# The first batch asked for on two queues, and one more warm-up transpose, in a macaron block

### What is the reference?

```python
def ffn(x, W_fc, W_proj):              # W_fc 512x128, W_proj 128x512
    h = jnp.square(jax.nn.relu(jnp.einsum('bsd,fd->bsf', x, W_fc)))
    y = jnp.einsum('bsf,df->bsd', h, W_proj)
    def step(mem, _):
        reset = spike_fn(mem - THRESHOLD)
        mem_new = BETA * mem + y - reset * THRESHOLD
        return (mem_new, spike_fn(mem_new - THRESHOLD))
    mem, spks = jax.lax.scan(step, jnp.zeros_like(y), None, length=5)
    return jnp.sum(spks, axis=0) / 5

def attn(x, Wk, bk, Wka, bka, Wv, bv, gamma, beta):
    h = layer_norm(x, gamma, beta)
    keys, values = h @ Wk.T + bk, h @ Wv.T + bv
    w = jnp.exp((keys @ Wka.T + bka) / sqrt(128))
    w = w / jnp.cumsum(w, axis=1)
    return jnp.cumsum(w * keys, axis=1) * values

x = x + 0.5 * ffn(_layernorm(x), W_fc, W_proj)
x = x + attn(_layernorm(x), ...)
x = x + 0.5 * ffn(_layernorm(x), W_fc, W_proj)
```

### What was edited?

The four tiles of the first batch are asked for alternately: 1 and 3 on SyncE's queue, 0 and 2 on ScalarE's. `proj_raw` moves from ScalarE's queue to SyncE's, behind tile 3 and ahead of the second batch. `fc_raw` stays on ScalarE's queue, now behind tiles 0 and 2. One transpose of the identity is added behind those of `fc_raw`.

```diff
@@ -192,7 +192,7 @@
-    WARM_UP, WARM_UP_TURN, WARM_UP_HALF, WARM_UP_FIRST = 14, 1, 3, 2
+    WARM_UP, WARM_UP_TURN, WARM_UP_HALF, WARM_UP_FIRST = 14, 2, 3, 2
@@ -348,8 +348,9 @@
         @block.sync
         def _(sp):
-            for t in range(NT):
+            for t in range(1, NT, 2):
                 sp.dma_start(x_of["first"][0][:, t, :], x_tiles[0][:, t, :]).then_inc(first_tile_loaded[t], 16)
+            sp.dma_start(proj_raw[:], w_proj.rearrange("d (c f) -> d c f", f=P)).then_inc(proj_loaded, 16)
             sp.dma_start(x_of["first"][1][:], x_tiles[1]).then_inc(x_loaded[1], 16)
@@ -454,8 +455,9 @@
         @block.scalar
         def _(act):
+            for t in range(0, NT, 2):
+                act.dma_start(x_of["first"][0][:, t, :], x_tiles[0][:, t, :]).then_inc(first_tile_loaded[t], 16)
             act.dma_start(fc_raw[:], w_fc.rearrange("(c p) d -> p c d", p=P)).then_inc(fc_loaded, 16)
-            act.dma_start(proj_raw[:], w_proj.rearrange("d (c f) -> d c f", f=P)).then_inc(proj_loaded, 16)
```

### What does the profiler show before the change?

The page is one execution under the profiler, slowest core; times in us unless marked ns, Lnnn a source line. Parts: engine busy times, 40 slices in busy tenths (PEclk is TensorE's granted clock), DMA queues, the critical chain, the costliest instruction groups (busy, mean ns, idle before and its releaser), DMA issues.

```text
span 152.5 us, 3003 instructions
## 1 busy us (share of the span) xinstructions
PE 145.6 (95%) x943; PEld 128.1 (84%) x943; DVE 126.1 (83%) x420; ACT 130.7 (86%) x254; POOL 108.8 (71%) x158
## 2 busy tenths in 40 slices
PE   5899999999999999999999999999999999999990
PEld 5789998988989898798988889789689798889790
DVE  2776288888889999999998999999979888845674
ACT  3248697999999999979999989899899997979772
POOL 1327416978999999995999999999999972350200
PEclk9999999999999999999999999999999999999999
DMA  4874000000000000000000020000020100220222
GB/s 136 259 205 140 4 2 0 0 0 4 2 0 2 2 4 0 0 0 0 4 0 0 2 69 4 2 0 0 0 73 2 52 19 0 69 73 0 69 66 72
DMA packets 10383, 5.10 MB, mean 33 GB/s; under 512 B 1152, under 2 KB 10240, under 8 KB 10368
## 3 DMA queue, kind: packets, MB, share of 16 engines
q1 hardware_dynamic: 9696, 4.40, 9.9%
q10 hardware_dynamic: 672, 0.52, 1.1%
HBM read 2.82 MB, written 2.10 MB: 32 GB/s over the span
## 4 chain that ended last, share of the span: by engine, by line
POOL 49%; PE 25%; issue 10%; DVE 6%; ACT 5%; DMA 2%; POOLq 0%; SPq 0%; DVEq 0%
POOL normed L394 11%; POOL normed_att L394 10%; PE work L961 10%; POOL rstd_att L388 8%; POOL rstd L388 7%; POOL guess_share L437 6%; POOL guess_sum L429 5%; PE hidden L901 3%; PE hidden L897 3%; PE hidden L898 3%; DMA x_first<-_attn_hidden_states_dram 2%; POOL sign_sum L421 2%; ACT signs L505 2%; PE work L910 2%; ACT relu L477 1%
## 5 line engine op out<-in xcount | busy, mean ns | idle before, releaser
L961 PE MATMUL work<-proj_t,square 128*128 128x128 f32 x480 | 61.7, 276 | 0.0
L961 PEld LDWEIGHTS work<-proj_t,square 128*128 128x128 f32 x480 | 58.9, 192 | 3.1 <-DVE square L665 0.8
L505 ACT ACTIVATE signs<-work 128x512 uint8<-128x512 f32 x73 | 41.2, 615 | 6.7 <-PE work L961 6.7
L477 ACT ACTIVATE relu<-hidden 128x512 f32<-128x512 f32 x64 | 37.9, 619 | 1.2 <-PE hidden L901 0.9
L482 ACT ACTIVATE square<-relu 128x512 f32<-128x512 f32 x53 | 34.2, 651 | 0.6
L388 POOL TENSOR_TENSOR rstd<-var_eps,minus_half 128x4 f32<-128x4 f32 x15 | 17.2, 1144 | 15.2 <-DVE neg_mean L599 15.2
L897 PE MATMUL hidden<-in_hi,fc_lo 128*128 128x512 f32 x64 | 27.8, 434 | 0.0
L901 PE MATMUL hidden<-in_lo,fc_hi 128*128 128x512 f32 x64 | 25.5, 399 | 0.2
L898 PE MATMUL hidden<-in_hi,fc_hi 128*128 128x512 f32 x64 | 25.3, 395 | 0.0
L394 POOL TENSOR_SCALAR normed_att<-x_att,neg_mean_att,rstd_att 128x128 f32<-128x128 f32 x32 | 16.6, 532 | 0.8
L394 POOL TENSOR_SCALAR normed<-x_second,neg_mean,rstd 128x128 f32<-128x128 f32 x32 | 15.9, 508 | 0.8
(11 more groups left out here) (119 smaller groups left out, 256.5 us busy)
## 6 DMA issues: line engine op xcount, KB each, us to landing
x_first<-_attn_hidden_states_dram SPq DMA_DIRECT2D x7, 256.0 KB, 3.6
out_dram<-x_out SPq DMA_DIRECT2D x7, 256.0 KB, 2.2
fc_raw<-in_L_ffn_W_fc_dram ACTq DMA_DIRECT2D x1, 256.0 KB, 3.4
x_first<-_attn_hidden_states_dram SPq DMA_DIRECT2D x4, 64.0 KB, 3.2
proj_raw<-in_L_ffn_W_proj_dram ACTq DMA_DIRECT2D x1, 256.0 KB, 3.7
out_dram<-x_out SPq DMA_DIRECT2D x4, 64.0 KB, 1.5
att_raw<-in_L_attn_Wk_dram SPq DMA_DIRECT2D x1, 64.0 KB, 3.2
att_raw<-in_L_attn_Wv_dram SPq DMA_DIRECT2D x1, 64.0 KB, 2.8
```

The costliest lines, as they stand in the source:

```text
L477: nc.scalar.activation(relu[j.lane][:, c, :], bank_of_hidden(j, c)[:], ACT.Relu).then_inc(relu_made[j.lane], 1)
L505: nc.scalar.activation(signs[j.lane][:, k, :], work[j.lane][:], func, bias=bias, scale=scale).then_inc(signs_made[j.lane], 1)
L961: last = nc.tensor.matmul(work[j.lane][:, tokens], square[j.lane][:, c, tokens], proj_t[:, c, :], start=(c == 0 and t == 0), stop=(c == NC ...
```

### What were the times without the change?

| what | us |
|---|---|
| median of two runs | 153.89 (153.24 to 154.55) |
| the profiled execution's own time | 154.31 |
| its span in the trace | 152.5 |
| busy: PE / PEld | 145.6 (95%) / 128.1 (84%) |
| busy: ACT / DVE / POOL | 130.7 (86%) / 126.1 (83%) / 108.8 (71%) |
| DMA, mean over the span | 33 GB/s |
| DMA, 2 to 7 us | 220 to 316 GB/s |
| granted clock of TensorE | 1.00 in every stretch, the opening too |

### What did the forecast say?

The prediction took TensorE to bound the kernel. 0.5 us gained in pace, less 0 to 0.2 us at the start, made about 0.4 us, from 153.89 to 153.5 us, range 152.7 to 154.3 us.

### Faster or slower?

About level: a run takes 0.47% more time than it did.

| | before | changed |
|---|---|---|
| median, us | 153.22 (42 executions) | 154.66 (43 executions) |
| lowest to highest, us | 152.98 to 154.77 | 152.71 to 155.26 |
| executions below 153.9 us | 35 of 42, around 153.2 | 11 of 43, around 152.9 |
| executions above 153.9 us | 7 of 42, around 154.7 | 32 of 43, around 154.8 |
| profiled execution: time, span | 154.31, 152.5 | 155.05, 153.2 |

The changed kernel is slower: ratio 1.0047, with a 95% interval of 1.0025 to 1.0069. The ratio leaves out executions more than 1.5% above the lowest of their kernel and lies near the ratio of the means of the rest (154.19 and 153.47 us); the ratio of the medians, 154.66 / 153.22 = 1.009, is larger, because the median goes from one level to the other.

A forecast was written before the change was run, and what follows sets the result against it.

The forecast's parts named there:

- Step 1: Whole kernel: TensorE, busy 95% of the span, bounds it, so what the opening gives back is kept almost one for one.
- Step 2: Opening: expanding weights used at 5.1 to 5.4 us, tile transposes from 6.4 to 6.7; start gains nothing or loses 0.2 us.
- Step 3: TensorE's pace: busy without a gap from 5.1 to 5.4 us, full pace at about 9 us, saving about 0.5 us.
- Step 4: Starting point: 153.89 us before, with TensorE at half pace until about 10.3 us, as in the profile before.
- The other side: Opening: competing weight loads land 0.5 us later than thought, warm-up ends in a gap over 1 us; time 154.5 us.

### Why the change made the kernel slower, and the forecast of a gain failed

**The main cause.** TensorE runs its opening at one of two paces, 0.21 us or 0.11 us for a transpose, and the change makes the late rise to the faster one the usual case. The change puts the 256 KB of expanding weights behind two tiles on their queue. They land 1.75 us later (at 5.86 us instead of 4.1) and are used 1.5 us later (5.90 instead of 4.38), and TensorE, whose warm-up ends at 4.80 us, idles for 1.10 us. In the profiled execution it stays at half pace until 10.5 us, through all of the opening's transposes; that this is so in most executions is read from their times. These have two levels, and the upper one was met by 7 of 42 executions before and by 32 of 43 after the change; that takes the median from 153.22 to 154.66 us. Two runs show the cause from both sides. The kernel before, with six warm-up transposes less, its loads untouched, took 154.53 us, and none of its 12 executions was below 153.9, against 27 of 35 with the full warm-up on the same chip. The changed kernel, with five more, its weights still at 6.03 us, took 153.42 us, with 9 of 12 below.

**How much the pace is worth.** Two profiled executions of the kernel before, without any change between them, took 153.16 and 154.31 us. Their transposes of the weights took 0.60 and 1.06 us, their first expansion started at 8.50 and 9.54 us. With the loads of the change and its late weights, an execution at full pace when the weights came (one warm-up transpose less) took 153.19 us, one at half pace 155.05 us: 1.9 us, of which the transpose can be 0.2.

**The granted clock does show it.** The part on the kernel before has it at 1.00 in every stretch and apart from the pace. That is not what the trace holds. Its records of the granted clock begin with an entry at the upper of the two levels (2.4 GHz), and nothing is recorded ahead of that; the profile's clock row prints 1.00 there all the same. The entry begins at 4.42 and 10.15 us in the two executions of the kernel before and at 10.54 us in the changed kernel. It begins at 6.91 us in the changed kernel with five warm-up transposes more, at 5.28 us with the loads alone (the changed kernel without its added transpose), at 4.60 us in the changed kernel with the expanding weights asked for first, and at 10.58 us in the kernel before with six transposes less. In each trace the transposes or products go from the slow to the fast duration there, or, with the loads alone, across the idle stretch around it.

The Trainium skill ("TensorE: Matmul & The Clock Gate", Part 1: The HAM clock gate) says that the array runs at half clock until it has been busy, and that the check for this runs free of the kernel's start, so that the same kernel warms up at different points from one execution to the next. The two executions of one program agree with that, 4.42 against 10.15 us. So do the changed kernel and its loads alone: both ran the same 14 transposes from 1.55 to 4.80 us and then idled, and in one the clock rose at 5.28 us, in the other at 10.54. The same section of the Trainium skill puts the penalty at under 1% of a typical span; here the distance between an early and a late rise is by itself 1.5 us (1.0%) between the levels of before and 1.9 us (1.2%) between those of the changed kernel, and the measurement decides.

**Step 1, that TensorE bounds the kernel, so that what its opening gives is kept to the end: right in what it forecast, not in its reason.** The first expansion was 0.67 us later in the profile after than in the one before (10.21 against 9.54), and the last store 0.7 us later; between the two executions of the kernel before it was 1.04 and 1.1 us. But of the kernel before's chain of waits GpSimd has 49% of the span and TensorE 25%, so its busy share of 95% doesn't make TensorE the bound (shares of the span, by engine):

```profile
POOL 49%; PE 25%; issue 10%; DVE 6%; ACT 5%; DMA 2%; POOLq 0%; SPq 0%; DVEq 0%
```

The chain begins with the opening, and what comes behind shifted with it.

**Step 2, that the weights take over the path: right in kind, too small in size.** The forecast had them used at 5.1 to 5.4 us; it was 5.90. Two issues of 0.45 us behind the landing at 4.1 us of before make 5.0, so the forecast left 0.1 to 0.4 us for a slower transfer, and it was 0.8: 4.2 us to landing instead of 3.4. This moved the tile transposes to 7.23 us rather than 6.4 to 6.7. The normalised tiles came 1.26 us earlier (4.81 instead of 6.07 us), where 0.6 to 0.9 had been estimated.

**Step 3, that full pace would come about 3.8 us after the idle stretch, at 9 us: wrong, and the step that turned the sign.** It came at 10.54 us, 4.6 us after TensorE went back to work. The 3.8 us had been read off a single execution as if it were a fixed delay, and of the other profiled ones only one comes near it (3.9 us in the kernel before with six warm-up transposes less): with the loads alone full pace came half a microsecond into the idle stretch. What the change altered is how often it comes early. By the number of transposes that TensorE did without a pause before its first idle stretch, the executions below 153.9 us were: none of 12 with 8 (the kernel before with six less); 11 of 43 with 14 (the changed kernel) and 6 of 12 with 14 (the loads alone); 35 of 42 with 19 (the kernel before) and 9 of 12 with 19 (the changed one with five more, then idle for 0.17 us); 8 of 12 with 20 (the expanding weights asked for first). That is a rough order over six kernels and not a measured rule.

**Step 4, the start: the profile before was taken for the usual case.** Its execution took 154.31 us, near the level that only one in six reaches, and it ran at half pace until 10.2 us. The gain of 0.4 us that the forecast hoped for at the expansion was something that most executions of the kernel before already had. The 153.89 us of before was the middle between one execution of each level (153.24 and 154.55), and no typical time.

**The other side** was named in the forecast: weights 0.5 us later than thought because both weight loads compete, a gap of over 1 us behind the warm-up, 154.5 us. The late weights and the gap came, and it had been given too little weight. That its time is so near 154.66 is in part luck: it meant 0.6 us over a start of 153.89, and the median rose by 1.44 us from 153.22. The reason given for the late weights is not shown either: with the expanding weights asked for first, and the projection weights on the other queue as in the changed kernel, they took 3.3 us to land.

**What the earlier tiles gave.** They did come earlier: the first half's reciprocal deviation (GpSimd, ahead of normalising) started at 4.06 us instead of 5.23. Behind late weights that is worth little: at the same pace the lower level went from 153.2 to 152.9 us, the upper one rose by 0.1 us. Asking for the weights ahead of tiles 0 and 2 gave 153.58 us, no better than the 153.37 us of before on that chip.

**What stays open.** Whether the added transpose has a part in the odds: with the loads alone 6 of 12 executions were on the lower level, against 11 of 43 with the transpose, and the ratio of 1.0012 (0.9972 to 1.0052) doesn't decide. Nor do 9 of 12 with five transposes more stand clear of those 6 of 12 from the same chip; they stand clear of the 11 of 43, for which the chip is not known. And the two runs that open or fill the gap also change how much warm-up there is, so a gap with unchanged warm-up work was not tried.

### To carry to other kernels

Where warm-up work fills the time until the first load, whoever delays that load should lengthen the warm-up by as much (here five transposes for 1.1 us, which brought the median back from 154.66 to 153.42 us). Before a profile is used for a forecast of an opening, compare its time with the other executions; if they fall on levels, find in the durations of equal instructions which level it shows, and forecast the levels and their odds apart. A clock row that shows 1.00 throughout is checked against the durations of equal instructions. A load split over two queues is issued sooner, but what is put behind it loses the issue time, and here 0.8 us more in landing. A busy share of 95% is no proof of the bound; the chain of waits is read for that.

### What was not expected of the hardware?

- One program has two times 1.5 us apart on one core, and the profile's clock row shows 1.00 for both. The duration of a transpose (0.11 or 0.21 us) tells them apart, and so does the start of the trace's first record of the granted clock (4.42 or 10.15 us).
- With the late weights, an idle stretch of 1.10 us was followed by half pace until 10.5 us and a time of 155.05 us, and one of 1.23 us by full pace at once and 153.19 us; the clock had risen inside it, at 5.28 us.
- 256 KB of weights took 3.1 to 3.4 us to land when asked for first (four profiles) and 4.2 to 4.3 us when asked for 0.93 us later, behind two tiles (three profiles).
